# Second attention: the weighted sum in two halves of 256 query columns

### What is the reference?

```python
q, k, v = (proj(wq, bq), proj(wk, bk), proj(wv, bv))      # 16 heads of width 16, B = 8, L = 1024
scale = 1.0 / math.sqrt(H)
scores = jnp.einsum('bhqd,bhkd->bhqk', q, k) * scale
attn = jax.nn.softmax(scores, axis=-1)
out = jnp.einsum('bhqk,bhkd->bhqd', attn, v)
```

### What was edited?

The weighted sum of one step becomes two sets of four matmuls in the second attention: queries 0 to 255 of all four heads between the second and the third scores of the step, queries 256 to 511 at its end, where the whole sum was. The first part of a unit's first step carries the wait for the values and for the copied accumulator; the second part reports the probabilities as used. The start flag is set for the first part alone. The first attention keeps its whole weighted sum in the middle of the step.

```diff
-                def weigh(g):
-                    u, w, (_, jj, _) = place(g)
-                    if w == 0:
-                        if u % 2 == 0:
-                            pe.wait_ge(s["v_in"][jj], 16 * (u // 4 + 1))
-                        wait(pe, s["ot_copied"], u)
-                    pe.wait_ge(s["pe_free"], at_ring["s", g, 3] + 1)
-                    for h in range(HG):
-                        last = nc.tensor.matmul(pO[h * VW:(h + 1) * VW, :], vals[:, jj, w, 0 if A else h, :],
-                                                probs[:, g % 2, h, :], start=(w == 0), stop=(w == WIN - 1),
-                                                tile_position=(0, h * VW))
-                    last.then_inc(s["probs_used"], 1)
+                def weigh(queries, last_part):
+
+                    def step(g):
+                        u, w, (_, jj, _) = place(g)
+                        if w == 0:
+                            if u % 2 == 0:
+                                pe.wait_ge(s["v_in"][jj], 16 * (u // 4 + 1))
+                            wait(pe, s["ot_copied"], u)
+                        pe.wait_ge(s["pe_free"], at_ring["s", g, 3] + 1)
+                        for h in range(HG):
+                            last = nc.tensor.matmul(pO[h * VW:(h + 1) * VW, queries], vals[:, jj, w, 0 if A else h, :],
+                                                    probs[:, g % 2, h, queries], start=(w == 0 and queries.start == 0),
+                                                    stop=(w == WIN - 1 and last_part),
+                                                    tile_position=(0, h * VW))
+                        if last_part:
+                            last.then_inc(s["probs_used"], 1)
+                    return step
...
-                        + ([(-1, 1, weigh)] if A else [])
+                        + [(-1, 1, weigh(slice(0, HALF) if A else slice(0, HALF // 2), A))]
                         + [(0, 1, scores(2)), (LEAD_MAX, 1, maximum(0, 0)), (0, 1, scores(3)), (LEAD_MAX, 1, maximum(0, 1))]
-                        + ([(0, 1, near_scores(2)), (0, 1, near_scores(3))] if A else [(-1, 1, weigh)])
+                        + ([(0, 1, near_scores(2)), (0, 1, near_scores(3))] if A else [(-1, 1, weigh(slice(HALF // 2, HALF), True))])
```

### What does the profiler show before the change?

How to read it: one execution, slowest core, us unless ns; L and a number is a source line. 1 busy time by engine, 2 the same in 40 slices (tenths; PEclk the granted TensorE clock), 3 DMA queues, 4 the chain that set the end, 5 groups by cost and what they waited for, 6 DMA issues and landing times. The chain is left out here.

```text
span 4859.4 us, 78132 instructions
## 1 busy us (share of the span) xinstructions
PE 4305.6 (89%) x26090; PEld 2297.0 (47%) x26090; DVE 3387.3 (70%) x7327; ACT 2869.8 (59%) x5516; POOL 1409.4 (29%) x1694
## 2 busy tenths in 40 slices
PE   7679999999999999968797859999999999965991
PEld 4345555555555555547464533333333333345661
DVE  5467777777777778737123869999999999935223
ACT  2247777777777777746111216888888888854110
POOL 3334444444444444416102850000000000016005
PEclk9769999999999999988898978999999999987996
DMA  6678888888888888835453751222222222132555
GB/s 213 207 238 259 264 271 251 264 258 272 264 262 265 258 259 262 261 102 196 155 176 118 284 179 53 68 63 64 68 65 62 65 68 68 49 114 103 184 177 155
DMA packets 589436, 846.02 MB, mean 174 GB/s; under 512 B 67895, under 2 KB 467247, under 8 KB 589080
## 3 DMA queue, kind: packets, MB, share of 16 engines
q1 hardware_dynamic: 576792, 808.74, 54.6%
q0 software_dynamic: 12288, 32.80, 2.2%
HBM read 466.57 MB, written 375.41 MB: 173 GB/s over the span
## 5 line engine op out<-in xcount | busy, mean ns | idle before, releaser
L888 ACT ACTIVATE Aa_probs<-Aa_pE 128x512 f32<-128x512 f32 x2048 | 1120.6, 605 | 445.8 <-PE Aa_pE L714 400.1
L813 DVE TENSOR_REDUCE Ba_nm<-Ba_pM 128x1 f32<-128x1024 f32 x1024 | 1204.4, 1218 | 133.6 <-PE Ba_pM L737 133.6
L888 ACT ACTIVATE Ba_probs<-Ba_pE 128x512 f32<-128x512 f32 x2048 | 1065.8, 605 | 238.0 <-PE Ba_pE L691 230.3
L816 DVE TENSOR_REDUCE Aa_mpart<-Aa_pM 128x1 f32<-128x512 f32 x1024 | 704.3, 688 | 385.3 <-PE Aa_pM L749 374.3
L737 PE MATMUL Ba_pM<-Ba_ks,Ba_qs 62*128 62x512 f32 x2048 | 818.7, 473 | 47.8 <-DMA Ba_ks<-kb_parts 44.0
L749 PE MATMUL Aa_pM<-Aa_ks,Aa_qs 62*128 62x512 f32 (+3 forms) x2688 | 839.9, 397 | 5.8 <-DMA Aa_ks<-ka_parts 2.2
L691 PE MATMUL Ba_pE<-Ba_qs,Ba_ks 64*128 64x512 f32 x2048 | 746.8, 446 | 52.9 <-ACT Ba_probs L888 23.2
L699 PE MATMUL Aa_pE<-Aa_qs,Aa_ks 64*128 64x512 f32 (+3 forms) x2048 | 648.4, 376 | 4.6 <-DMA Aa_qs<-maxima 3.0
L691 PEld LDWEIGHTS Ba_pE<-Ba_qs,Ba_ks 64*128 64x128 f32 x2048 | 338.0, 185 | 637.4 <-ACT Ba_probs L888 553.9
L699 PEld LDWEIGHTS Aa_pE<-Aa_qs,Aa_ks 64*128 64x128 f32 x2048 | 336.3, 184 | 509.9 <-ACT Aa_probs L888 491.5
L775 PE MATMUL Aa_pO<-Aa_probs,Aa_vals 128*32 128x512 f32 x4096 | 546.4, 605 | 9.5 <-ACT Aa_probs L888 6.9
(11 more groups left out here) (247 smaller groups left out, 4792.5 us busy)
## 6 DMA issues: line engine op xcount, KB each, us to landing
Aa_bias<-relative_rows SPq DMA_DIRECT2D x512, 384.0 KB, 5.6
relative_rows<-Aa_relsb SPq DMA_DIRECT2D x512, 382.0 KB, 5.5
Aa_qs<-q_parts SPq DMA_DIRECT2D x384, 64.0 KB, 3.8
Aa_ks<-ka_parts SPq DMA_DIRECT2D x192, 128.0 KB, 5.8
Ba_qs<-q_parts SPq DMA_DIRECT2D x384, 64.0 KB, 2.3
Ba_ks<-kb_parts SPq DMA_DIRECT2D x192, 128.0 KB, 4.5
q_parts<-Ap_parts SPq DMA_DIRECT2D x32, 512.0 KB, 2.8
attended<-Aa_osb SPq DMA_DIRECT2D x64, 256.0 KB, 6.2
```

Of the source, the lines that this page charges most:

```text
L813: nc.vector.reduce_max(nm[:, u % 2, at:at + 1], both, AX.X, negate=True).then_inc(s["max_free"], 1)
L816: nc.vector.reduce_max(mpart[:, u % 2, at, 0:1], first, AX.X).then_inc(s["max_free"], 1)
L888: nc.scalar.activation(probs[:, g % 2, HEADS[n], :], pE[:, at_ring["s", g, n] % RING, :], ACT.Exp).then_inc(s["pe_free"], 1)
```

### How fast was the old version?

| what | value |
|---|---|
| time, median of 3 runs | 4873.29 us (4871.81 to 4876.94) |
| profiled execution, its own time | 4861.18 us |
| its span | 4859.4 us |
| TensorE matmuls busy | 4305.6 us (89%) |
| VectorE busy | 3387.3 us (70%) |
| ScalarE busy | 2869.8 us (59%) |
| weighted sums of the second attention, first to last start | 2940.6 to 4289.5 us |
| maxima of the second attention, VectorE | 1204.4 us in 1024 reductions |
| exponentials of the second attention, ScalarE | 1065.8 us in 2048 |

### Did it help?

About level: a run takes 0.36% less time than it did.

| kernel | median us | lowest to highest | ratio to before (95% interval) |
|---|---|---|---|
| before | 4872.6 | 4860.97 to 4876.94 | |
| after | 4854.2 | 4844.28 to 4866.69 | 0.9964 (0.9951 to 0.9977) |

The kernel became faster by 18 us by the medians, 11 to 24 us by the interval. The profiled executions differ by less, 4859.4 and 4849.3 us of span, and show where: from the first to the last copy of the accumulator, 63 units apart, before took 4290.2 - 2962.4 = 1327.8 us and after 4274.3 - 2959.0 = 1315.3 us. A unit went from 21.08 to 20.88 us. Behind the start of the last copy, where nothing was changed, the kernel after took 5.8 us longer (575.0 against 569.2 us), so a difference of some microseconds between two executions need not be the change's.

What follows compares the result with a forecast made beforehand. With TensorE's order as the new bound, 61 us gained in steps stood against about 61 us of accumulator wait; the earlier 3 us and some slack came off that wait, leaving about 10 us gain: 4863 us, range 4812 to 4912.

Steps and rivals of the forecast that it cites:

- the wait for the accumulator: In one second-attention step of eight, a half sum waits about 1 us for ScalarE's copy, about 61 us over 64 units.
- The gain of a step: Second attention: a step takes 2.48 us instead of 2.60, gaining 0.12 us over 512 steps, 61 us.
- The slack that I took off: Some slack in steps after the accumulator's wait, taken off its cost with the earlier 3 us; no separate size given.
- 2.36 us of maxima: VectorE's two maxima in a second-attention step, 2.36 us busy, still fit in the new step of 2.48 us.
- The fastest case: Second-attention steps held only by VectorE's 2.36 us, giving about 4812 us; no chance of its own.
- The way to the other side: Each of two TensorE switches costs 0.05 us more: step 2.58 us, about 4920 us; chance of slower 0.30.

### Why was the prediction right, and which of its terms missed?

**What bounds the kernel where the change acts.** The prediction said that the fourth scores matmul waits for the first exponential to free a score bank, and that the weighted sum stands behind that wait. That held, and the runs say it more exactly. With three score banks and four scores a step, one chain closes the loop: the scores behind the weighted sum, their exponential (0.53 us later), the scores three places on (0.65 us later), the weighted sum (0.43 us later), the next scores (0.99 us later). That is 2.60 us, the step before. Moving the undivided sum doesn't open the chain: with the whole sum in the middle of the step, the scores still waited 0.46 us for a bank, and the links were 0.53, 0.65, 0.49 and 1.00 us, 2.67 us a step. There the sum also waited for the last of its own exponentials, which is where 0.49 us instead of 0.43 come from. That kernel took 4983.16 us, 2.3% more than before, the larger part of it by the wait for the accumulator (61.8 us). Nor does the split gain by itself: with both halves together at the step's end it took 4879.95 us, no difference from before that can be measured. Of the orders that were run, only two halves apart break the chain, since the scores three places on now stand behind half a sum that TensorE works through while the exponential runs. With a half sum the same links add up to 0.53 + 0.65 + 0.43 + 0.57 = 2.18 us, an estimate from these starts, which is less than the 2.46 us that TensorE needs for its own work. That half of the sum goes into the wait was the right picture for the two halves, but it would also have favoured the whole sum in the middle, which is slower; I expected that run at about 4810 us and was wrong.

The Trainium skill ("Perfetto Trace Analysis", Optimization Strategy) says that the same gap repeating on the engine that should be saturated can mean too little SBUF or PSUM for the next tile. The trace before agrees: the 0.39 us in front of the fourth scores of an ordinary step is such a gap, and its releaser is the exponential that frees one of three score banks. No run gave the scores a fourth bank.

**The gain of a step.** Forecast: a half sum 0.57 us to the next scores, a half step 1.24 us, a step 2.48 us instead of 2.60, 61 us over 512 steps. Measured: 0.57 us, 1.23 us and 2.46 us. The gain is 0.14 us a step, 72 us over 512; this term was 10 us too small. The half sum was sized with 0.2 us of filling and draining, which no row shows; what the starts show is 0.15 us of a sum, whole or half, that doesn't go with its columns, where the prediction had 0.14 us.

**The wait for the accumulator, the main reason why so little is left.** Forecast: about 1 us in each of 64 units, 61 us, with TensorE in order behind it. That held. Measured: the first half sum of a unit starts 1.66 us into its step instead of 0.66, TensorE idles 0.93 us there, and that step takes 3.46 us instead of 2.46. With the sum of a unit's first step left whole at the step's end, where the copy has almost arrived, the kernel took 4804.08 us, 50 us under the changed kernel's median. With only ScalarE's order altered, so that the copy comes ahead of the first exponential, TensorE's wait fell from 59.8 to 13.2 us and the kernel took 4809.53 us. So the change gained about 72 us in its steps and gave about 60 us of them back at the accumulator, because half of the sum now comes before the copy that it needs.

**The slack that I took off.** The prediction counted 3 us for the wait as it was and some 7 us more for slack in later steps, to arrive at a gain of about 10 us. The slack didn't exist: the steps behind the wait took the same 2.46 us as the others, as TensorE sets their pace and has nothing to spare. The two misses, 10 us too little and 7 us too much, nearly cancel, so that the forecast gain comes as near as it does is partly luck. By the measured steps the sum is 72 us, less 63 us (1.00 us in the first step of 63 units), and with 3 us for the wait as it was, 12 us; the trace shows 12.5 us between the first and the last copy of the accumulator. The medians say 18 us, with an interval of 11 to 24 us; what lies between 12.5 and 18 us isn't put down to any step. Behind the last copy, where nothing was changed, the two profiled executions differ by 5.8 us.

**VectorE.** The prediction said that its 2.36 us of maxima still fit, and that held. But 2.36 us was read as a pace, and it is the length of two records that overlap: one behind the other the maxima start 1.14 us apart, so VectorE alone could go at about 2.28 us a step, an estimate from that spacing. The fastest case that the prediction named, 4812 us, rested on that reading.

**The way to the other side.** It asked for 0.05 us more at each of the two switches. The measured half step was 0.01 us shorter than the forecast one, so that case fell.

### What carries over to other kernels?

Where tiles rotate through fewer buffers than a step has, follow the chain that runs from a tile's start through its consumer to the next use of the buffer: a long block of work inside that chain costs its whole length, moving it whole can leave the chain as it was, and dividing it so that no lap holds all of it shortens the path. Before a piece is moved earlier, list what its first piece waits for in the rare steps too; a wait of 1 us once in eight steps ate 60 of 72 us here, and one changed line in ScalarE's order took most of it away. An engine without idle time in its rows isn't yet the bound; compare its spacing with the spacing it reaches when nothing holds it.

### What did the runs show of the hardware?

Splitting a sum of 512 columns into two of 256 costs 0.01 us a step when the halves stand together, and by the starts about 0.33 us when score matmuls stand between them. The parts of that 0.33 us: a weighted sum follows the second scores after 0.33 us where the next scores follow after 0.24; the scores behind it come 0.99 us after a whole sum and 0.57 us after a half, so 0.15 us of either don't go with the columns; and the scores behind a sum are 0.33 us from the next instead of 0.24. In front of those next scores the weight load starts 0.10 us behind the matmul before them (3017.10 against 3017.00 us), where between other scores it starts together with that matmul (3017.26 us in the kernel before); that the 0.09 us come from there is argued, no run varied it. So a step without any wait is four scores at 0.24 us, 0.84 us of weighted sum and 0.33 us for each visit to it. With two visits that gives the 2.46 us of the trace, from which the parts are taken; no run shows a step of one visit without a wait.

The share of busy matmuls says little over a whole stretch. In the 340 us from 2960 us on it was 327.5 us before, with a wait of 0.39 us in each step, and 324.8 us after, so it fell although the ordinary steps became faster. The fall is the wait for the accumulator, 16.1 us in that stretch: in one ordinary step matmuls are busy for 2.53 of 2.60 us before and 2.46 of 2.46 after, and with the sum of a unit's first step left whole they are busy for 339.8 of the 340 us. The Trainium skill ("Perfetto Trace Analysis", Identifying the Most-Contended Engine) says that matmul busy time is not a good measure of how close a kernel is to its limit, and the trace agrees in that the kernel before shows 96% while each step holds the wait. As better measures it names the share of peak arithmetic, which was not worked out here, and the busy share of weight loads. The loads were busy for 130.0 us of the stretch before, 123.6 after and 130.1 with the first step's sum left whole, so they didn't show the bound either, and the starts of the matmuls did.
